# Attention weights and tokens laid out transposed in memory, instead of transposed on TensorE

**Trace summary.** The page is one execution under the profiler, slowest core; times in us unless marked ns, Lnnn a source line. Parts: engine busy times, 40 slices in busy tenths (PEclk is TensorE's granted clock), DMA queues, the critical chain, the costliest instruction groups (busy, mean ns, idle before and its releaser), DMA issues. The chain is left out here.

```text
span 1529.9 us, 26957 instructions
## 1 busy us (share of the span) xinstructions
PE 1341.4 (88%) x7329; PEld 1114.1 (73%) x7336; DVE 1087.0 (71%) x2644; ACT 910.6 (60%) x2169; POOL 482.8 (32%) x396
## 2 busy tenths in 40 slices
PE   5799999999999999999999999998623498799986
PEld 4678878878878887887888888887412376677775
DVE  3588888877877887787787788887847756745322
ACT  2576677666666666676666676666246373454422
POOL 2232233322342232332322332322012153534443
PEclk9899999999999999999999999999855699899998
DMA  4221122212122111212211222111144111010000
GB/s 151 61 72 35 36 65 60 51 49 55 35 58 69 47 35 49 57 47 63 62 35 36 56 63 53 51 36 35 55 172 178 42 42 42 1 42 34 8 28 28
DMA packets 49419, 83.89 MB, mean 55 GB/s; under 512 B 11024, under 2 KB 17168, under 8 KB 47760
## 3 DMA queue, kind: packets, MB, share of 16 engines
q1 hardware_dynamic: 49296, 82.63, 18.9%
HBM read 36.45 MB, written 4.19 MB: 27 GB/s over the span
## 5 line engine op out<-in xcount | busy, mean ns | idle before, releaser
L435 ACT ACTIVATE probs<-probs,neg_max 128x128 f32<-128x128 f32 (+3 forms) x512 | 285.5, 560 | 208.5 <-DVE neg_max L589 208.2
L664 DVE TENSOR_TENSOR pT_lo<-ps_t,pT_hi 128x512 fp32r<-128x512 f32 (+1 forms) x384 | 217.8, 594 | 87.4 <-ACT pT_hi L491 69.9
L753 PE MATMUL ps_s<-k_st,q_st 128*128 128x256 f32 (+2 forms) x1024 | 221.7, 338 | 18.8 <-DVE neg_max L589 17.0
L589 DVE CUSTOM_DVE_ANT_0 probs<-ps_s,mask 128x128 f32<-128x128 f32 (+3 forms) x512 | 228.0, 481 | 2.2 <-PE ps_s L753 2.0
L753 PEld LDWEIGHTS ps_s<-k_st,q_st 128*128 128x128 f32 x1024 | 157.6, 190 | 39.7 <-DVE neg_max L589 27.4
L357 POOL TENSOR_TENSOR o_lo<-o_sum,o_hi 128x512 fp32r<-128x512 f32 x64 | 82.0, 1282 | 320.2 <-ACT o_hi L450 320.2
L491 ACT ACTIVATE pT_hi<-ps_t 128x512 fp32r<-128x512 f32 (+1 forms) x384 | 174.5, 527 | 5.5 <-PE ps_t L798 2.4
L798 PE MATMUL ps_t<-ident,probs 128*128 128x128 f32 x1280 | 162.0, 274 | 11.9 <-ACT probs L435 11.9
L810 PE MATMUL ps_o<-pT_hi,v_st 128*128 128x256 f32 (+2 forms) x512 | 168.8, 340 | 0.3 <-DVE o_sum L597 0.3
L341 POOL TENSOR_TENSOR k_st<-k_tmp,k_st 64x512 fp32r<-64x512 f32 x32 | 41.2, 1288 | 391.4 <-ACT k_st L418 391.4
L810 PE MATMUL ps_o<-pT_lo,v_st 128*128 128x256 f32 (+2 forms) x512 | 155.7, 326 | 0.0
(11 more groups left out here) (201 smaller groups left out, 2978.0 us busy)
## 6 DMA issues: line engine op xcount, KB each, us to landing
q_st<-q_tmp SPq DMA_DIRECT2D x512, 64.0 KB, 2.0
k_st<-k_st SPq DMA_DIRECT2D x64, 128.0 KB, 2.3
raw<-in_L_attn_Wq SPq DMA_DIRECT2D x16, 256.0 KB, 2.8
y<-in_x SPq DMA_DIRECT2D x4, 1024.0 KB, 9.7
raw<-in_L_attn_Wo SPq DMA_DIRECT2D x16, 256.0 KB, 3.1
w_gu<-in_fside_t SPq DMA_DIRECT2D x4, 1024.0 KB, 4.8
stage<-in_up_t SPq DMA_DIRECT2D x4, 1024.0 KB, 11.2
w_gu<-in_fside_BxS2xS SPq DMA_DIRECT2D x4, 1024.0 KB, 5.5
```

What stands on the lines that cost most here:

```text
L435: act.activation(probs[:, h % 2, SO[i]:SO[i] + SW[i]], probs[:, h % 2, SO[i]:SO[i] + SW[i]], ACT.Exp, bias=neg_max[:, h % 2, i:i + 1], sca ...
L589: dve.tensor_tensor_reduce(out=probs[:, h % 2, SO[i]:SO[i] + SW[i]], in0=ps_s[:, i % 2, 0:SW[i]], in1=mask[:, L - SW[i]:L], scale=-SCALE, ...
L664: dve.tensor_tensor(pT_lo[:, d, :], ps_t[:, k, 0:P * w].rearrange("p (w c) -> p w c", c=P), f32(pT_hi[:, d, :]), ALU.subtract).then_inc(p_ ...
L753: i = pe.matmul(dst, a, c, start=(j == 0), stop=(j == len(terms) - 1))
```

**Timings so far.**

- median of 3 runs: 1534.27 us (1533.23 to 1534.5)
- profiled execution: 1531.72 us, span 1529.9 us
- busy over the span: TensorE 1341.4 (88%), VectorE 1087.0, ScalarE 910.6, GpSimd 482.8 us
- busy from 190 to 1040 us (850 us): TensorE 818.42, VectorE 689.29, ScalarE 576.34, GpSimd 268.42 us; granted clock 1.00
- busy from 0 to 40 us: TensorE 22.91, VectorE 13.98, ScalarE 12.35, GpSimd 8.99 us
- one GpSimd subtraction of 128x512 (o_lo): 1282 ns
- one VectorE subtraction of 128x512 (xT_lo, from PSUM): 687 ns

**Reference program.**

```python
def attn(x, Wq, Wk, Wv, Wo):           # HQ, HKV, HD = 32, 8, 64; G = 4
    q = rope((x @ Wq.T).reshape(B, L, HQ, HD))
    k = rope((x @ Wk.T).reshape(B, L, HKV, HD))
    v = (x @ Wv.T).reshape(B, L, HKV, HD)
    attn = einsum('bkgql,...', q, k) * HD ** -0.5      # causal
    out = softmax(where(causal, attn, -inf)) @ v
    return out.reshape(B, L, HQ * HD) @ Wo.T
x = layernorm(x + attn(x, Wq, Wk, Wv, Wo))
x = layernorm(x + expert_ffn_int8(x, fside, ctx))
x = layernorm(x + sign_ffn(x, up_weight, down_weight, ...))
```

**Modification.** The host hands over x, Wq, Wk with Wv, and Wo in transposed layouts as well (`x_t`, `wq_t`, `wkv_t`, `wo_t`), with the even and odd rows of q and k already apart. All weight transposes and token transposes on TensorE are gone, and so are their fills of `m0`. ScalarE makes the hi parts from SBUF, whole tiles at once; the lo parts of weights are made by GpSimd instead of VectorE. Weights are converted in other heads: Wo both in head 0 of batch 1, Wk/Wv in head 0 and Wq both in head 1 of batch 2. The transposed tokens pass through the tile `y`, which gets the tokens as they lie afterwards, by a second load; the conversion of batches 2 and 3 moves from the prologue into heads 0 and 1 of the first unit.

```diff
-        M0_BEFORE = ["q0", "q1", "kv weights", "even", "odd", "kv", "vT", "kv", "even"]
-        M0_ORDER = [["odd", "vT", "kv", "even"], ["o0", "odd", "o1", "vT", "kv", "even"],
-                    ["kv weights", "odd", "q0", "vT", "q1", "kv", "even"], ["odd", "vT", "kv", "even"]]
+        M0_BEFORE = ["even", "odd", "kv", "vT", "kv", "even"]
+        M0_ORDER = [["odd", "vT", "kv", "even"]] * B
...
             if b == 2 and not last:
-                return [["kv weights"], ["q0"], ["q1"], []][h]
-            return [["o0"], ["o1"], [], []][h] if b == 1 else []
+                return [["kv"], ["q0", "q1"], [], []][h]
+            return ["o0", "o1"] if (b, h) == (1, 0) else []
+        def x_later(g, b, h):
+            return range(8 + 4 * h, 12 + 4 * h) if isinstance(g, int) and g == 0 and b == 0 and h < 2 else []
...
# SyncE
+            load_weights(0, ["q0", "q1"])
+            sp.dma_start(y[:, 0:QT, :], x_t[0].rearrange("p (k l) -> p k l", k=KT)).then_inc(x_in[0], 16)
+            load_weights(0, ["kv"])
...
+            def load_x(b):
+                sp.wait_ge(x_lo, KT * (b + 1))
                 sp.dma_start(y[:, b * QT:(b + 1) * QT, :], x_v[b, :, :, :]).then_inc(x_in[b], 16)
...
# GpSimd
+            def low_weights(g, what):
+                pool.wait_ge(w_hi, w_count(g, what))
+                slot, hi, lo = weight_tiles(what)
+                pool.tensor_tensor(lo, raw[:, slot, :], f32(hi), ALU.subtract).then_inc(w_lo, 1)
...
+                    for what in weights_in(g, b, 0):
+                        low_weights(g if what[0] == "o" else g + 1, what)
                     if not (first and b == 0):
                         if not (last and b == B - 1):
                             low_k(u + 1, (b + 1) % 2)
                         low_o(u - 1, 1, (b + 1) % 2)
                     if not (last and b == B - 1):
                         rotate_q(u + 1)
+                        for what in weights_in(g, b, 1):
+                            low_weights(g + 1, what)
                         low_q(u + 1)
# ScalarE
+                slot, hi, _ = weight_tiles(what)
+                act.activation(hi, raw[:, slot, :], ACT.Copy).then_inc(w_hi, 1)
...
+            def x_part(t):
+                b, k = divmod(t, KT)
+                act.wait_ge(x_in[b], 16)
+                act.activation(xT_hi[:, b, k, :], y[:, t, :], ACT.Copy).then_inc(x_hi, 1)
...
                         for what in weights_in(g, b, h):
-                            high_weights(g, m0_fill(g, b, what), what)
+                            high_weights(g if what[0] == "o" else g + 1, what)
+                        for t in x_later(g, b, h):
+                            x_part(t)
                         if more:
                             exp(n + 1, (h + 1) % 2, 0)
# VectorE
+                dve.tensor_tensor(xT_lo[:, b, k, :], y[:, t, :], f32(xT_hi[:, b, k, :]), ALU.subtract).then_inc(x_lo, 1)
...
-                            if k == 0:
-                                for what in weights_in(g, b, h):
-                                    low_weights(g if what[0] == "o" else g + 1, what)
+                        for t in x_later(g, b, h):
+                            x_part(t)
# TensorE
-                        for what in weights_in(g, b, h):
-                            transpose_weights(m0_fill(g, b, what), g if what[0] == "o" else g + 1, what)
...
+                            pe.wait_ge(w_lo, w_count(g, "o1"))
                             project_out(m1_fill(g, b, "out0"), u - 1, 0, 0)
...
+                                if b == 2:
+                                    pe.wait_ge(w_lo, w_count(g + 1, "kv"))
                                 project(m0_fill(g, b, "kv"), (b + 2) % B, "kv")
...
+                                if b == 2:
+                                    pe.wait_ge(w_lo, w_count(g + 1, "q1"))
                                 project(m0_fill(g, b, "even"), (b + 2) % B, "even")
```

More of the change, by code:

```diff
@@ L31, with build @@
 PT_BLOCKS = 11
-def build(nc, x, wq, wk, wv, wo, fside, fside_t, ctx, ctx_t, up_t, down_t, up_s, down_s, out_s, cos_t, sin_t, out):
+def build(nc, x, x_t, wq_t, wkv_t, wo_t, fside, fside_t, ctx, ctx_t, up_t, down_t, up_s, down_s, out_s, cos_t, sin_t, out):
     with nc.sbuf_tensor("y", [P, TT, D], F32) as y, nc.sbuf_tensor("ident", [P, P], F32) as ident:
-        build_attention(nc, x, wq, wk, wv, wo, cos_t, sin_t, y, ident)
+        build_attention(nc, x, x_t, wq_t, wkv_t, wo_t, cos_t, sin_t, y, ident)
         build_rest(nc, y, ident, fside, fside_t, ctx, ctx_t, up_t, down_t, up_s, down_s, out_s, out)
@@ L56, in center, with build_attention @@
     return i
-def build_attention(nc, x, wq, wk, wv, wo, cos_t, sin_t, y, ident):
+def build_attention(nc, x, x_t, wq_t, wkv_t, wo_t, cos_t, sin_t, y, ident):
     with ExitStack() as es:
@@ L120, in build_attention @@
         consts = sem("consts")
-        x_t = sem("x_t")
         x_hi = sem("x_hi")
@@ L128, in build_attention @@
         w_hi = sem("w_hi")
+        w_lo = sem("w_lo")
         v_copied = sem("v_copied")
@@ L185, in m0_fill @@
         def m0_fill(g, b, what):
-            if isinstance(g, int) and g == HKV - 1 and b == B - 2:
-                return g * sum(len(w) for w in M0_ORDER) + len(M0_BEFORE) + place(M0_ORDER[:b] + [["odd", "vT"]], b, what)
             return g * sum(len(w) for w in M0_ORDER) + (len(M0_BEFORE) + place(M0_ORDER, b, what))
@@ L216, in weights_in, with weight_tiles, w_count, prologue @@
             if b == 2 and not last:
-                return [["kv weights"], ["q0"], ["q1"], []][h]
-            return [["o0"], ["o1"], [], []][h] if b == 1 else []
-        def prologue(x_tile, step):
+                return [["kv"], ["q0", "q1"], [], []][h]
+            return ["o0", "o1"] if (b, h) == (1, 0) else []
+        def weight_tiles(what):
+            j = int(what[1]) if what != "kv" else 0
+            if what[0] == "q":
+                return [2, 0][j], *(t[:, 2 * j:2 * j + 2, :, :].rearrange("p k e c -> p (k e c)") for t in (wqT_hi, wqT_lo))
+            if what == "kv":
+                return 1, *(t[:, :, :].rearrange("p k c -> p (k c)") for t in (wkvT_hi, wkvT_lo))
+            return j, *(t[:, j, :] for t in (woT_hi, woT_lo))
+        def w_count(g, what):
+            if what[0] == "o":
+                return g * 5 + (4 + int(what[1]))
+            order = ["q0", "q1", "kv"] if isinstance(g, int) and g == 0 else ["kv", "q0", "q1"]
+            return g * 5 + (order.index(what) + 1)
+        def prologue(x_part, step):
             at = 0
             for j, what in enumerate(M0_BEFORE[:-1]):
-                for t in range([0, 0, 0, 4, 2, 2, 2, 2][j]):
-                    x_tile(at)
+                for t in range([4, 1, 1, 1, 1][j]):
+                    x_part(at)
                     at += 1
-                step(j + 1, what, 1 if j == 7 else 0)
-            for t in range(at, TT):
-                x_tile(t)
+                step(j + 1, what, 1 if j == 4 else 0)
+        def x_later(g, b, h):
+            return range(8 + 4 * h, 12 + 4 * h) if isinstance(g, int) and g == 0 and b == 0 and h < 2 else []
         def groups(eng, body):
@@ L245, in load_weights @@
                 for what in items:
[L246 to L253, removed]
+                    slot = weight_tiles(what)[0]
+                    if what == "kv":
+                        src = wkv_t[g, :, :]
                     else:
                         j = int(what[1])
[L256 to L260, removed]
+                        src = (wq_t if what[0] == "q" else wo_t)[g, :, D * j:D * (j + 1)]
+                    sp.dma_start(raw[:, slot, :], src).then_inc(raw_in, 16)
+            load_weights(0, ["q0", "q1"])
+            sp.dma_start(y[:, 0:QT, :], x_t[0].rearrange("p (k l) -> p k l", k=KT)).then_inc(x_in[0], 16)
+            load_weights(0, ["kv"])
             sp.dma_start(cos_sb[:, :], cos_t).then_inc(const_in, 16)
@@ L263, in _ @@
             for b in range(1, B):
+                sp.dma_start(y[:, b * QT:(b + 1) * QT, :], x_t[b].rearrange("p (k l) -> p k l", k=KT)).then_inc(x_in[b], 16)
+            def load_x(b):
+                sp.wait_ge(x_lo, KT * (b + 1))
                 sp.dma_start(y[:, b * QT:(b + 1) * QT, :], x_v[b, :, :, :]).then_inc(x_in[b], 16)
@@ L291, in _ @@
             move_k(0, 0)
+            load_x(0)
             sp.wait_ge(scored, 1)
             move_k(1, 1)
[L296 to L301, removed]
+            load_x(1)
             def body(g):
+                first = isinstance(g, int) and g == 0
                 last = isinstance(g, int) and g == HKV - 1
@@ L307, in body @@
                     if b == 0:
-                        load_after(g, "q1")
+                        sp.wait_ge(w_lo, g * 5 + 3)
                         load_weights(g, ["o0", "o1"])
                     if b == 1 and not last:
-                        sp.wait_ge(m0_full, m0_fill(g, 1, "o1"))
+                        sp.wait_ge(w_lo, g * 5 + 5)
```

(103 more changed lines are left out.)

**Forecast.** The prediction took TensorE to bound attention: 23 us of transposes plus 8.8 us of bank waits, 32 us at most, less 9 us turned into other waits, leaves 23. With 5 us at the start: 1534 - 23 - 5 = 1506 us, range 1490 to 1521.

**After the run.** The kernel now needs 1.9% less time.

The changed kernel takes 1504.68 us (median of 4 executions, 1504.13 to 1508.23) where the kernel before takes 1533.75 us: a ratio of 0.9814 (95% interval 0.98 to 0.9828), 29 us less. Timed again beside the experiments it took 1507.24 us (1503.30 to 1510.79), ratio 0.9834 (0.9814 to 0.9855).

A forecast was written before the change was run, and what follows sets the result against it.

The forecast's parts named there:

- TensorE sets the pace, so some 23 us of transposes come off the path: Attention stage: TensorE busy 818 of 850 us; 37 transpose sets at 0.64 us leave it, about 23 us shed.
- VectorE is no new limit: Attention stage: VectorE, busy 689 of 850 us, loses its subtractions, those for Wo alone 10.9 us.
- The 8.8 us that TensorE waits for VectorE to read Wo out of the bank lose their reason: Bank m0 in attention: TensorE's waits of 5.0 + 3.8 us before refilling it after a transposed Wo lose their reason.
- 9 us turn into other waits, as the two Wo heads have no other work in that place: Each group's two Wo heads: maxima met earlier, perhaps a wait for probs; 9 of 32 us lost, 23 remain.
- GpSimd takes the subtractions and makes nobody wait: Attention groups: GpSimd, busy a third of the time, takes subtractions at 1.28 us each, 6.4 us per group of about 127.
- the slower ending: GpSimd's slower subtractions before its q, k and output work make TensorE wait 5 us or more per group: about 1545 us; chance 0.05.
- The start: scores 9 us earlier, 4 us lost in the first unit, net 5: Prologue and unit 0: first scores near 43 us instead of 52.4; eight VectorE subtractions of 0.69 us lose about 4; net 5.

**Why the prediction was right, and where its reasons were wrong.**

The prediction was 1506 us (1490 to 1521), and the kernel took 1504.68, against 1533.75 before. That the sum holds is luck. Its largest term, 23 us for transposes taken off TensorE, was worth far less; VectorE's relief, counted as nothing, and the release of the bank were worth more; the errors made up for each other.

**The main cause** is that weights no longer pass from TensorE through a PSUM bank to ScalarE and VectorE and back to TensorE. Six of the eight groups of heads shrink from 780.25 to 757.74 us, by 22.5 us. With both engines' work put back, 20 transposes per group on TensorE and a 0.62 us subtraction in five heads on VectorE, but with nobody waiting for the transposed tiles, they took 767.55 us. So 12.7 of the 22.5 us do not come back with the engines' work: they are the hand-over of the bank and what came with it. About 7.6 us of them lie around the two heads that load Wo, where TensorE waited 7.4 us until VectorE had read a transposed Wo tile. The other 5.0 us lie around the heads that load Wk/Wv and Wq, where TensorE's weight loads waited 6.2 us for the same reason, in part while matmuls still ran. How much of these 5 us is the hand-over was not taken apart: VectorE was also busy 2.7 us longer before than in that run (an estimated 1.8 us, at the 9.7 us that 14.7 us of its time cost), ScalarE's copies stood in other heads, and the hand-over was not put back alone. The other 9.8 us are VectorE's time: put back alone, 767.41 us.

**TensorE sets the pace, so some 23 us of transposes come off the path**: this step failed. The transposes put back alone, read by nobody, cost 4.7 us in the six groups and 5.8 or 3.2 us in the whole kernel (1510.43 against 1504.68 and 1507.24 us); on top of VectorE's time they cost 0.1 us. A part is size: 30 sets put back made TensorE busy 11.4 us longer, 0.38 us a set and not the 0.64 that was counted; a set lasts 0.60 us in the trace, and in the heads that load Wk/Wv and Wq the next matmul starts 0.35 us into it. The larger part is the path. TensorE is busy 96% of the six groups before the change, but a head is a chain of three engines: scores, row maxima on VectorE, exponentials on ScalarE, transposes of the probabilities. TensorE's extra work between a head's second and third score products fills a wait for the maxima that otherwise shows: that wait is 11.5 us with the transposes put back, 16.8 without. The Trainium skill's page "Perfetto Trace Analysis", in its section on identifying the most-contended engine, says that the matmul busy share is not a good measure of how close one is to the roofline. The trace agrees that it misleads here: a share of 96% did not make those transposes dear.

**VectorE is no new limit**: wrong as a reason to count its relief as nothing. VectorE is idle for 147 of the 780 us, and yet its time is on the chain of a head: subtractions put back on it cost 9.7 us, and with two in one head, ahead of the last two maxima, 15.4 us (1525.29 us in all).

**The 8.8 us that TensorE waits for VectorE to read Wo out of the bank lose their reason**: right, and too small. In the six groups these waits were 7.4 us and are gone; the residue above is 12.7 us.

**9 us turn into other waits, as the two Wo heads have no other work in that place**: the direction is right. The waits for the maxima grew by 5.2 us over the six groups, and the transposes put back alone cost nothing around the Wo heads. The waits for the probabilities fell by 0.8: ScalarE's two Wo copies in one head did no harm that shows.

**GpSimd takes the subtractions and makes nobody wait**: right for TensorE. Its waits on GpSimd are 1.1 us after, 1.2 before; the slower ending, in which they would have grown by 5 us per group, did not come.

**The start: scores 9 us earlier, 4 us lost in the first unit, net 5**: the direction is right, the sizes are off. The first scores came 6.8 us earlier in one profile and 9.3 in another, and 4.0 and 8.2 us of that were left at the first probability transposes. The conversions of batches 2 and 3, moved into the first unit, took back 5.4 us (with them left out, a lead of 4.9 us was still 4.9 after them). The prediction counted only VectorE's subtractions there; TensorE also stood waiting 4.43 us for one head's probabilities, and its granted clock over 10 us around that was 0.66, against 1.00 with the conversions left out. At the end of the first group the net was -0.1 and 5.0 us in the two executions; when the first loads landed and how long TensorE's clock stayed at the lower level made most of that difference.

**What to carry to other kernels.**

A high busy share does not make an engine the one that sets the pace; put its work back alone, with nobody waiting for it, before you count its time as gain. Work that leaves an engine also takes a hand-over with it (a bank that one engine fills and two others must read before the next fill), and that can be worth more than the busy time. When an element-wise operation is moved from PSUM to SBUF operands, look at which engine takes it and what GpSimd does at that moment.

**What the runs showed of the hardware.**

A VectorE subtraction with both operands in SBUF was held up while GpSimd ran. With weights subtracted on VectorE in the head where GpSimd rotates q, one 128x512 subtraction took 4.51 us instead of 0.69, until GpSimd's four instructions behind one another were done, and the kernel took 1569 us. In the changed kernel itself the tokens' subtractions take between 0.67 and 1.79 us; the longest, in the timeline of VectorE and GpSimd at the start, ends 0.55 us after the GpSimd instructions beside it:

```profile
31.26 2.50 POOL L366 TENSOR_TENSOR q_tmp<-q_tmp 128x512 fp32r<-128x512 f32 x2
...
32.52 1.79 DVE L621 TENSOR_TENSOR xT_lo<-y,xT_hi 128x512 fp32r<-128x512 f32 x1 [3.83 <-ACT xT_hi L473]
```

With one operand from PSUM the range before the change was 0.679 to 0.693 us. The Trainium skill's page "SBUF — State Buffer", in its section on who interferes with whom, states that a VectorE instruction with two SBUF inputs contends with a GpSimd instruction that reads SBUF; its summary of rules for kernel authors states that the second to issue blocks until the first is done. The trace agrees, and the 4.51 us show that the wait can span several GpSimd instructions in a row. It is not always VectorE that waits: elsewhere in the same run a Wq subtraction took its usual 0.67 us while a GpSimd instruction, begun 0.46 us before it by the trace, lasted 2.29 us instead of 1.30. Going by these starts, the second to issue did not wait there.

At the end of a loop pass VectorE stands idle for about 2.7 us with nothing shown that it waits for, in the kernel before too. Where instructions ahead of the loop were taken out and VectorE's loop body stayed as it was, a second idle stretch of 1.4 to 1.5 us appeared in each of five passes, TensorE waited and went on at the lower clock (0.63 us a matmul and not 0.39), the end of each pass took 2.5 to 2.9 us longer, and the kernel was 9 us slower than the changed one beside it (1516.25 against 1507.24 us). Variants of a looped kernel are therefore better compared over the same stretch than by their whole time. That the code's position causes it was not tried.
